# Mixture-of-experts results scattered per tile pair, read back and added in the layer that follows

**Profiler page.** How to read it: one execution, slowest core, us unless ns; L and a number is a source line. 1 busy time by engine, 2 the same in 40 slices (tenths; PEclk the granted TensorE clock), 3 DMA queues, 4 the chain that set the end, 5 groups by cost and what they waited for, 6 DMA issues and landing times. The chain is left out here.

```text
span 2183.8 us, 64436 instructions
## 1 busy us (share of the span) xinstructions
PE 1751.8 (80%) x26892; PEld 1043.2 (48%) x26892; DVE 1490.3 (68%) x2755; ACT 981.5 (45%) x1689; POOL 883.1 (40%) x888
## 2 busy tenths in 40 slices
PE   5999999986494479888998899889873962789986
PEld 1222222224384247766776677667643851334332
DVE  3888888855553288878878788877535541487874
ACT  3788888772010244444444444444220210565653
POOL 1444444412425175556555555655205234021210
PEclk8899999996797679999999999999985985999998
DMA  5800000002121000000000000000021111000000
GB/s 187 249 1 2 1 2 2 1 1 102 53 65 51 15 6 18 18 18 13 21 21 9 18 18 18 13 18 18 18 91 52 61 54 28 0 0 5 10 10 15
DMA packets 71611, 71.14 MB, mean 33 GB/s; under 512 B 9520, under 2 KB 65968, under 8 KB 70832
## 3 DMA queue, kind: packets, MB, share of 16 engines
q1 hardware_dynamic: 64944, 52.59, 7.9%
q0 software_dynamic: 6400, 14.69, 2.2%
HBM read 27.40 MB, written 29.36 MB: 26 GB/s over the span
## 5 line engine op out<-in xcount | busy, mean ns | idle before, releaser
L1055 DVE TENSOR_REDUCE work<-psum 128x1 f32<-128x512 f32 x512 | 325.7, 685 | 66.4 <-PE psum L893 54.0
L986 ACT ACTIVATE work<-psum 128x512 f32<-128x512 f32 x512 | 277.7, 596 | 90.3 <-PE psum L904 78.6
L893 PE MATMUL psum<-work 32*128 32x512 bf16 x1024 | 197.6, 396 | 12.8 <-POOL work L835 6.0
L904 PE MATMUL psum<-work 32*128 32x512 bf16 x1024 | 199.6, 384 | 8.7 <-ACT work L986 8.6
L1518 ACT ACTIVATE work<-psum 128x512 f32<-128x512 f32 x128 | 76.6, 598 | 254.3 <-PE psum L1277 254.2
L1628 POOL TENSOR_TENSOR work<-work,w 128x512 f32<-128x512 f32 x128 | 140.0, 1094 | 120.6 <-DVE work L1707 113.2
L1277 PE MATMUL psum<-xn,w 128*128 128x256 f32 x512 | 151.7, 421 | 34.0 <-DVE work L1711 24.3
L1638 POOL TENSOR_TENSOR work<-work 64x512 f32<-64x512 f32 x128 | 162.5, 1270 | 24.7 <-PE psum L1299 16.7
L916 PE MATMUL psum<-work 128*32 128x512 f32 x1024 | 138.1, 612 | 4.9 <-ACT work L986 4.9
L893 PEld LDWEIGHTS psum<-work 32*128 32x128 bf16 x1024 | 44.9, 92 | 191.5 <-DVE work L1055 114.8
L2163 ACT ACTIVATE work<-psum,work 128x256 f32<-128x256 f32 x96 | 40.3, 471 | 213.4 <-PE psum L2078 213.4
(11 more groups left out here) (334 smaller groups left out, 3958.0 us busy)
## 6 DMA issues: line engine op xcount, KB each, us to landing
moe_in<-sq SPq DMA_DIRECT2D x32, 512.0 KB, 6.7
sq<-work SPq DMA_DIRECT2D x320, 32.0 KB
work<-expert_w SPq DMA_DIRECT2D x2, 4624.0 KB, 14.4
work<-moe_in SPq DMA_DIRECT2D x52, 128.0 KB, 2.1
moe_out<-work POOLq DMA_DIRECT2D x48, 128.0 KB, 2.6
w<-weights SPq DMA_DIRECT2D x1, 3422.0 KB, 11.5
x<-x_in SPq DMA_DIRECT2D x1, 2048.0 KB, 8.3
out<-x SPq DMA_DIRECT2D x8, 256.0 KB, 2.0
```

Of the source, the lines that this page charges most:

```text
L893: mm = pe.matmul(bank_of("max", n), qop[rows(r), Q % QBUF, part, qt * P:(qt + 1) * P], kop[rows(r), Q // KV % 2, part, :], start=part == 0 ...
L904: mm = pe.matmul(bank_of("exp", n), kop[rows(r), Q // KV % 2, part, kt * P:(kt + 1) * P], qop[rows(r), Q % QBUF, part, :], start=part == 0 ...
L986: act.activation(E[:, kt % 2, r, :], bank_of("exp", n), ACT.Exp).then_inc(exped, 1)
L1055: dve.tensor_reduce(mx[:, Q % 2, qt, r:r + 1], bank_of("max", n), AX.X, ALU.max).then_inc(maxed, 1)
```

**Timings so far.**

| what | us |
|---|---|
| timed runs, median | 2173.2 |
| profiled execution | 2185.48 |
| its span | 2183.8 |
| TensorE / VectorE / ScalarE / GpSimd busy | 1751.8 / 1490.3 / 981.5 / 883.1 |
| one indirect gather on GpSimd (64 of them): duration, mean idle ahead of it | 0.947, 0.38 |
| one indirect scatter of tokens on GpSimd (64): duration | 0.985 |
| store of one tile's results, issue to landing (48) | 2.6 |
| gather of 128 rows, issue to landing | 2.5 |
| turn of one batch of results on TensorE, add on VectorE | 1.12, 0.69 |

**Reference program.**

```python
x = x + attn_a(layernorm(x))      # 8 batches of 512 tokens
x = x + moe(layernorm(x))         # 8 experts, the best 2 scores of a token
x = x + infini(layernorm(x))
x = x + moe(layernorm(x))
x = x + ssm(layernorm(x)); x = x + ffn(layernorm(x)); x = x + rwkv(layernorm(x)); x = x + ffn(layernorm(x))

def moe(x):
    scores = softmax(x @ gate_w + gate_b)            # and the top 2 of 8 kept
    out = 0
    for i in range(8):                               # a later expert overwrites an earlier one
        y = relu((x * w[i]) @ w1[i] + b1[i]) @ w2[i] + b2[i]
        out = where(w[i] > 0, y, out)
    return out
```

**Patch.** The scaled tokens carry their row number as a 129th column (`ROW = P + 1`, tokens now in `sent`). In the tile loop VectorE keeps these numbers (`keep_ids`) and GpSimd scatters the results straight into token order, two indirect DMAs per tile in place of one plain store; rows of padding go to spare rows. After the loop SyncE reads the result back into `rs` by eight plain DMAs, one per batch, and nothing in the layer waits for them. The next layer turns and adds each batch in front of its norm (`turn_arrived`). Both expert registers of a pass are read at the start of the pass. Each layer's semaphores are raised inside the layer before it, with no block of their own. Each MoE layer has its own `moe_in`, so that twice the bytes are zeroed at the start, by longer rows. Three memsets of the infini layer go from VectorE to GpSimd.

```diff
-def start_counters(nc, counters):
-    with nc.Block() as block:
-        @block.sync
-        def _(sp):
-            for counter in counters:
-                sp.sem_inc(counter, ONE)
+def start_counters(sp, counters):
+    for counter in counters:
+        sp.sem_inc(counter, ONE)
...
+def turn_arrived(pe, s, b, count, bank):
+    pe.wait_ge(s.read_back[b], count)
+    for n in range(4):
+        i = 4 * b + n
+        mm = pe.transpose(bank[:, n * P:(n + 1) * P], s.rs[:, i * P:(i + 1) * P], s.ident)
+    return mm
...
 # infini, TensorE and VectorE; called ahead of centers(p), and two pairs ahead in the products
+        def arrive(p):
+            if p > 1:
+                pe.wait_ge(s.logged, ONE + done // 2 + p - 1)
+            for u in range(2):
+                turn_arrived(pe, s, 2 * p + u, 16, s.bank(4 + 2 * (p % 2) + u)).then_inc(arrived, 1)
+            pe.wait_ge(result_added, ONE + 2 * p + 2)
...
+        def arrive(p):
+            for b in (2 * p, 2 * p + 1):
+                dve.wait_ge(arrived, ONE + b + 1)
+                dve.tensor_tensor(s.x[:, batch(b)], s.x[:, batch(b)], s.bank(4 + b % 4), ALU.add).then_inc(result_added, 1)
...
 # tail, TensorE, ahead of the rounds and in each round
         fold()
+        arrive(0)
...
                 time_mixed(b[RWKV])
+            if live(rnd + 1, turn[SSM]):
+                arrive(rnd + 1)
             if on[SSM]:
                 pre(b[SSM])
...
 # MoE, SyncE
+        for u in range(2):
+            sp.wait_ge(stored[u], TILES_MOE // 2 * 32)
+        for b in range(B):
+            sp.dma_start(s.rs[:, batch(b)].rearrange("p (n f) -> p n f", n=4),
+                         s.moe_out[SPARE + b * T:SPARE + b * T + T, :].rearrange("(n p) f -> p n f", p=P)).then_inc(s.read_back[b], 16)
...
 # MoE, GpSimd
         with pool.Fori(0, TILES_MOE // 2) as pair:
             t = pair * 2
+            pool.wait_ge(ids_ready, ONE + pair + 1)
             for u in range(2):
                 pool.wait_ge(out_ready, ONE + t + (u + 1))
-                pool.dma_start(s.moe_out[bass.ds(t * R + u * R, R), :].rearrange("(m p) f -> p m f", p=P),
-                               tile_out[:, u, :].rearrange("p (m f) -> p m f", m=2)).then_inc(stored[u], 16)
+                pool.sem_inc(out_seen, 1)
+                for m in range(2):
+                    pool.indirect_dma_start(out=s.moe_out[:, :], out_offset=bass.IndirectOffsetOnAxis(ap=ids_i[:, u, m:m + 1], axis=0),
+                                            in_=tile_out[:, u, m * P:(m + 1) * P], in_offset=None).then_inc(stored[u], 16)
             for u in range(2):
-                pool.wait_ge(stored[u], pair * 16 + 16)
+                pool.wait_ge(stored[u], pair * 32 + 32)
                 pool.sem_inc(out_free, 1)
-        for u in range(2):
-            pool.wait_ge(stored[u], TILES_MOE // 2 * 16)
-        pool.wait_ge(back_rows, ONE + 1)
-        for i in range(TOK):
-            pool.indirect_dma_start(out=by_token[:, i * P:(i + 1) * P], out_offset=None, in_=s.moe_out[:, :],
-                                    in_offset=bass.IndirectOffsetOnAxis(ap=row_back[:, i:i + 1], axis=0)).then_inc(gathered[i // 4], 16)
...
 # MoE, VectorE
+        def keep_ids():
+            dve.tensor_copy(ids, tile_in[:, :, :, P]).then_inc(ids_kept, 1)
...
         with dve.Fori(0, TILES_MOE // 2) as pair:
             t = pair * 2
+            experts_next = [expert_of(t + (u + 2)) for u in range(2)]
...
+            dve.wait_ge(ids_kept, ONE + pair + 1)
+            dve.wait_ge(out_free, ONE + t)
+            dve.tensor_tensor(ids_i, ids, s.spare_rows.rearrange("p (n m) -> p n m", n=2), ALU.max).then_inc(ids_ready, 1)
+            dve.wait_ge(ids_ready, ONE + pair + 1)
+            keep_ids()
             for u in range(2):
                 dve.wait_ge(down_ready, ONE + t + (u + 1))
-                dve.wait_ge(out_free, ONE + t)
                 dve.tensor_tensor(tile_out[:, u, :].rearrange("p (m f) -> p m f", m=2), ...
                 dve.wait_ge(out_ready, ONE + t + (u + 1))
-                stage(t + (u + 2), u)
-        for b in range(B):
-            dve.wait_ge(result_turned, ONE + b + 1)
-            dve.tensor_tensor(s.x[:, batch(b)], s.x[:, batch(b)], s.bank(b % 6), ALU.add).then_inc(x_added, 1)
-        dve.wait_ge(x_added, ONE + B)
+                stage(experts_next[u], u)
```

More of the change, by code:

```diff
@@ L53, with norm_pe @@
 PAIRS = B // 2
-def norm_pe(pe, s, done, between=None, before_last=None):
+def turn_arrived(pe, s, b, count, bank):
[4 more added lines that the diff above has]
+    return mm
+def norm_pe(pe, s, done, between=None, before_last=None, arrive=None):
     first = done // 2
     def centers(p):
+        if arrive:
+            arrive(p)
         if p > 1:
@@ L120, in norm_act, with norm_dve @@
     roots(3)
-def norm_dve(dve, s, done, between=None):
+def norm_dve(dve, s, done, between=None, arrive=None):
     first = done // 2
+    if arrive:
+        arrive(0)
+        arrive(1)
     for p in range(PAIRS):
@@ L130, in norm_dve @@
                           s.rs[:, pair_of(p)], ALU.mult).then_inc(s.normed, 2)
+        if arrive and p + 2 < PAIRS:
+            arrive(p + 2)
 def tail_layer(nc, s, ctx, done, tag):
@@ L151, in tail_layer @@
         each("gate_ready"), each("up_ready"), each("silued"), each("h_ready"), each("down_ready"), each("added"))
+    arrived, result_added = sem("arrived"), sem("result_added")
     consts, folded, fold_kept, zeroed = sem("consts"), sem("folded"), sem("fold_kept"), sem("zeroed")
@@ L201, in uses @@
     def uses():
-        order = [("fold", 0), ("fold", 1), ("fold", 2)]
+        order = [("fold", 0), ("fold", 1), ("fold", 2), ("arrived", 0)]
         for rnd in range(ROUNDS):
@@ L216, in uses @@
                 order += [(what, b[RWKV]) for what in ("keys", "values", "recept")]
+            if live(rnd + 1, turn[SSM]):
+                order.append(("arrived", rnd + 1))
             if on(SSM):
@@ L249, in released @@
             return added[layer], n + 1
-        return {"gates": (bx_kept, n + 1), "keys": (exponents, 3 * n + 3), "values": (v_kept, n + 1), "recept": (r_kept, n + 1),
+        return {"arrived": (result_added, n + 1), "gates": (bx_kept, n + 1), "keys": (exponents, 3 * n + 3), "values": (v_kept, n + 1), "recept": (r_kept, n + 1),
                 "pre": (tanhed, n + 1), "post": (scaled, n + 1), "variance2": (logged2, n + 1),
                 "wkv_out": (added[RWKV], n + 1)}[what]
-    start_counters(nc, counters)
+    yield counters
     block = ctx.enter_context(nc.Block())
@@ L292, in center, with arrive @@
                 pe.wait_ge(added[before[layer]], ONE + b + 1)
+            else:
+                pe.wait_ge(result_added, ONE + b + 1)
             pe.matmul(take("center", layer, b), s.cent, s.x[:, batch(b)], start=True, stop=True).then_inc(centered[layer], 1)
+        def arrive(b):
+            turn_arrived(pe, s, b, 32, take("arrived", b)).then_inc(arrived, 1)
         def variance(layer, b):
@@ L620, in quotient, with add_arrived @@
             dve.scalar_tensor_tensor(kv, peak, 0.5, den, ALU.mult, ALU.mult).then_inc(wkv_ready, 1)
+        def add_arrived(b):
+            dve.wait_ge(arrived, ONE + b + 1)
+            dve.tensor_tensor(s.x[:, batch(b)], s.x[:, batch(b)], bank_of("arrived", b), ALU.add).then_inc(result_added, 1)
         def add_wkv(b):
@@ L637, in _ @@
         fold()
+        add_arrived(0)
         for rnd in range(ROUNDS):
@@ L664, in _ @@
                 exponents_of(b[RWKV])
+            if live(rnd + 1, turn[SSM]):
+                add_arrived(rnd + 1)
             if on[FFN2]:
@@ L676, in _ @@
         dve.wait_ge(added[FFN2], ONE + B)
-    return counters
 HEADS, KV, HD = 16, 4, 8
@@ L804, in _ @@
         s.load_rest(sp)
+        start_counters(sp, s.next_counters)
         sp.wait_ge(tables, ONE + 16)
@@ L1132, in sem @@
         return counters[-1]
+    restart_set, arrived, result_added = sem("restart_set"), sem("arrived"), sem("result_added")
     consts, beta_ready, beta_math, affine = sem("consts"), sem("beta_ready"), sem("beta_math"), sem("affine")
@@ L1269, in _ @@
     def _(pe):
-        norm_pe(pe, s, done)
+        def arrive(p):
[4 more added lines that the diff above has]
+            pe.wait_ge(result_added, ONE + 2 * p + 2)
+        norm_pe(pe, s, done, arrive=arrive)
         pe.wait_ge(affine, ONE + B)
-        pe.wait_ge(consts, ONE + 5)
+        pe.wait_ge(consts, ONE + 4)
         def project(u, n):
@@ L1652, in weigh @@
                                ALU.mult).then_inc(weighed, 1)
-        pool.wait_ge(consts, ONE + 5)
+        pool.memset(zexp, 0.0).then_inc(consts, 1)
+        pool.memset(kb, 0.0).then_inc(consts, 1)
+        pool.memset(state, 0.0).then_inc(consts, 1)
+        pool.wait_ge(consts, ONE + 4)
         for n in range(6):
@@ L1676, in _ @@
     def _(dve):
[L1677 to L1681, removed]
+        dve.memset(restart, 1.0).then_inc(restart_set, 1)
+        dve.wait_ge(restart_set, ONE + 1)
```

(106 more changed lines are left out.)

**Outcome.** The edit saved 3.9% of the run time.

The kernel after takes 2087.7 us (median of four runs, 2085.6 to 2092.1) against 2173.0 us before: ratio 0.9608, 95% interval 0.9586 to 0.9629, so 85 us faster. The profiled execution took 2085.59 us, its span is 2083.8 us.

What follows compares the result with a forecast made beforehand. It took GpSimd alone, with 32 gathers at about 1.25 us each, to set the end behind each tile loop. Gains of 76 + 12 + 3 less 10 and 9 made 72 us, so 2101 us, between 2082 and 2124.

Steps and rivals of the forecast that it cites:

- The gathers go: Behind each tile loop, 47.7 us with 32 GpSimd gathers fall to about 9 us, saving 38 us a layer, both 76.
- Raising semaphores ahead of time: Between layers, blocks vanish: about 5.3 us before the tail, 3 for infini, 1.5 for each of three more; 12 in all.
- Given back in infini: In front of infini's norm, eight batches are turned (1.12 us) and added (0.69 us), covered by nothing else: about 10 us lost.
- Given back in the tail: In the tail, the first batch costs 2.5 us, each later one up to 1.1 us on a busy TensorE: 9 us lost.
- The tile loop: In the tile loop, early register reads shorten the 8.64 us pass, with GpSimd's round limiting it: 3 us gained over 24 passes.
- the round through GpSimd: In the tile loop, GpSimd's start, four scatters, landing and two small id operations take together about 8.2 us round the buffer.
- The strongest way to be slower: In the tile loop, late-landing scattered rows lengthen every pass by 3.5 us, costing 84 us: 2188 us; chance of slower 0.03.

**Why the prediction was right, and where it was off.**

The forecast was 72 us of gain; 85 were measured, inside the range given. The main cause is the end of the tile loop: before, GpSimd issued 32 gathers at 1.25 us each while TensorE and VectorE waited. With the scatter in the loop and eight plain reads alone, the kernel took 2104.7 us (2175.1 for the kernel before, measured beside it), and the two stretches from the last bias add to the next layer's first work shrank by 69.6 us together. Point by point:

- *The gathers go: 38 us for each layer.* Right. In the kernel after those two stretches are 86.1 us shorter (56.2 to 14.4, 58.6 to 14.3). 9.6 us of that belong to the semaphores (the same stretches with their blocks alone put back), which leaves 76.5 us against 76 forecast. What stays of the gathers' stretch was forecast at 9 us and took 10.4 to 10.6, since the eight reads were issued in 4.7 and 4.9 us; the 3 us taken for them named no row.
- *Raising semaphores ahead of time: 12 us in all.* Right, if a little small; its own terms (5.3 us ahead of the tail, 3 ahead of infini and 1.5 for each of three more) add up to 12.8. With the blocks put back the gaps ahead of the tail, infini and the two MoE layers grew by 5.9, 3.7, 1.8 and 1.8 us, and the kernel by 13 us. The start of the kernel, where a block went as well, was not put back; its first matmul comes 2.7 us earlier.
- *Given back in infini: 10 us.* The size is right, its norm took 36.5 us in place of 26.5, but its parts were not told. The turns took TensorE 5.1 us, and it waited 6.0 us for the adds, pair by pair.
- *Given back in the tail: 9 us.* Near: 7.0 us (340.4 to 347.4).
- *The tile loop: 3 us gained over 24 passes.* This is the step that was mis-sized: both loops together are 12.3 us shorter (95.1 to 89.6 and 95.4 to 88.6). The mechanism was as forecast. The early register reads do shorten the chain of TensorE and VectorE below 8 us (7.63 us with nothing else changed), and the round through GpSimd does hold it up; that round, estimated at 8.2 us, measured 7.97. That it came so near is partly luck: the landing adds only 1.4 us behind the last scatter, not 2.5, since its 2.3 us count from the start of that scatter, and the add of 0.4 us was left out. But 3 us did not follow from those figures: against the 8.64 us that the forecast read from one pass, 8.2 us over 24 passes would have been 10.6 us, and against the mean of 8.48 us (passes of before take 8.36 to 8.64) it would have been 6.7. The forecast gives no reason for taking less.
- *The strongest way to be slower, scattered rows that land late and lengthen each pass by 3.5 us.* It did not come: the row numbers waited 0.5 to 0.7 us for GpSimd to release the buffers, and a pass grew by 0.34 us over what it would be without the scatters.

Put into the forecast's sum, the measured terms give 76.5 + 13.2 + 12.3 - 10.0 - 7.0 = 85.0 us, as the medians have it; with medians that move by some 4 us between sets of runs, so close a match is luck. The shares of the single parts fit less closely: 68 to 71 us for the scatter alone, 10 to 13 for the semaphores, 7 to 12 for the registers (medians or loops), less 11 to 14 for turning and adding in the next layer. They make 75 of the 85 us if all go by the ratios to before, and 84 with the medians and the loops.

Turning and adding in the next layer is a part of the change that loses time. With the turn and the add put back into the MoE layer the kernel took 2076.6 us, 11 us less than the one after. In the MoE layer they overlap the issue and the landing of the reads and lengthen it by 3.7 and 4.2 us; in the next layer they lie in front of a norm and in the rounds of the tail, which took 11.7 and 7.5 us longer. Some 2 to 4 of the 11.7 us go with TensorE's clock: without turns the same norm took 24.8 us at a mean granted clock of 0.95, but 26.5 at 0.82 and 28.4 at 0.74 in the kernel before and with the scatter alone. The forecast had both prices about right (10 and 9 us given back) and did not ask what the same work would cost where it came from.

The Trainium skill, page "DMA: Bandwidth & Descriptors", section "SWDGE vs HWDGE vs iDMA", has a rule: irregular transfers go through GpSimd, plain ones through SyncE or ScalarE. The kernel after follows it, and the traces show what that is worth here: a gather of 64 KB came every 1.25 us on GpSimd and a plain store of 128 KB occupied it for 1.04 us, while SyncE issued plain reads of 256 KB one every 0.6 us (eight in 4.74 us).

**What to carry to other kernels.**

Where one engine writes descriptors for a long row of indirect transfers at the end of a loop, move the indirection to the transfer that the loop makes anyway, and let plain transfers do the rest; count then the round add, scatter, landing, buffer free against the pass. Before work is moved into the next stage, look whether it would fit into a wait that stays where it is: here the issue and the landing of the reads had room for most of it. And take a loop's gain from passes times difference, with the mean pass of the rows, and put doubt into the range.

**What the runs showed of the hardware that was not expected.**

- A scatter that starts while VectorE's weight copy runs ends 0.83 us behind the end of the copy. In one pass of the kernel after the copy ran from 664.90 to 665.66, and the scatter that started at 665.14 took 1.35 us instead of 0.96; with 0.25 to 0.62 us of the copy left, 24 of the 96 scatters took 1.08 to 1.45 us; with 0.11 us left or less they took 0.95 to 0.96. The order matters: with the registers read late 24 scatters started 0.05 to 0.08 us ahead of a copy and took 0.95 to 0.96 us, and the copy its usual 0.76. The Trainium skill, page "SBUF — State Buffer", section "SBUF: two separate sides", says that a float32 copy from SBUF to SBUF on VectorE can keep GpSimd from writing descriptors; the trace agrees for scatters that start during the copy.
- With a register read from memory between them VectorE stood idle for 0.85 to 0.91 us between add and copy, twice in every pass, and for 0.13 us without. Both read ahead took 0.85 us off the pass (8.48 to 7.63 us), not twice 0.7, since the matmuls came to be the next limit: TensorE had waited 0.65 us for the first copy in each of 22 passes, and then never did.
- A block in which one engine only raises the semaphores of the next layer cost 1.8 to 5.9 us, depending on the layer.
